# Quantised weight tiles two experts ahead of the mixture stage, and a pair of turned tiles in one PSUM bank

## The chip, the cores and the metric

The kernel runs on one core of a Trainium2 chip. The time is the time on the device in microseconds, the median of several runs. The kernel of before took 1076.08 us (three runs, 1073.92 to 1076.86).

## What is computed

The input x is 16 sequences of 128 rows of 512 numbers. Four layers follow each other, each added to its input:

```
x = x + attention_sigmoid(layernorm(x), ctx, ctx)        # stage A
x = x + mixture(layernorm(x), w_cls, bias, w_gate_up, w_down)   # stage B
x = x + attention_16_heads(layernorm(x), ctx, ctx)       # stage C
x = x + ffn(x, ternary(w_gate_up), ternary(w_proj))      # stage D
```

The mixture sends every row to some of 32 experts; expert e computes `silu(x @ gate) * (x @ up) @ down` on the rows that chose it, at most 256 of them, and each result is multiplied by the row's weight and added to the row. The last layer uses quantised weights: in every group of 64 numbers a bf16 weight w becomes -s, 0 or +s, with s the mean of |w| in the group.

```
scale = clip(mean(abs(w_g)), 1e-8);  q = clip(round(w_g / scale), -1, 1);  w_hat = q * scale
```

## The kernel before, in words

Stage A computes the first layer and the routing. Stage C and D are one later block. Between them lies stage B, the function `stage_b`, and the change touches only it. Each engine has its own program there, a loop over 32 steps (8 rounds of 4, `steps`), one for each expert, and semaphores hold the programs together. Stage B does two jobs at once: the 32 experts, and the quantising of the 48 weight tiles (128 x 512) of the last layer. An even expert has two tiles (one of gate/up, one of the projection, `proj` 1), an odd one a single tile. `load_first`, called in stage A, loads the first four experts' weights and the first four tiles.

The work of one expert e, in the order of the data:

- GpSimd gathers its rows (`gather`, L751, two halves of 128), four experts ahead of the expert whose results it adds.
- TensorE turns them (`turn`, L842), ScalarE copies them out of PSUM (`keep_x`, L806).
- TensorE computes gate and up (`gate_up`, L858), ScalarE the silu (L784), VectorE the product h (`multiply`, L916).
- TensorE multiplies by the down weights (`down`, L874), ScalarE (L823, semaphore y_kept[0]) and VectorE (L943, y_kept[1]) scale one half each, GpSimd adds the rows to the sums in DRAM (`add_rows`, L762).

An expert with more than 128 rows has a second half; TensorE does the extra matmuls in a branch on a value that it loads from SBUF (`both`). In the trace `x64` at L858 instead of `x32`, and `x8` at L874 instead of `x4`, are such experts.

The work of one tile t: SyncE loads it (L605); ScalarE makes a bf16 copy, absolute values and signs (`narrow`, L790 to L792, semaphore wb_ready); VectorE quantises in eight instructions (`quantise`, L921 to L930, out_ready); TensorE turns it in four transposes (`turn_tile`, L886, q_turned) into the first half of PSUM bank 7 (`turn_bank`); ScalarE copies it (`keep`, L798, q_kept); SyncE stores it (L707, L709).

The order of step i of before, engine by engine:

```
SyncE    load the tiles after those of i; load gate/up of i+4; store the tiles of i-1; load down of i+4
ScalarE  narrow tiles i; keep_x(i+2); silu(i+1); keep tiles i-1; y half 0 of i
TensorE  turn(i+2); gate_up(i+1); turn tiles i-1; down(i)
VectorE  quantise tiles i; multiply(i+1); y half 1 of i
GpSimd   gather(i+4); add_rows(i)
```

After the last step each of SyncE, ScalarE and TensorE still handles the tile of the last expert. In `turn_tile` TensorE waits until all tiles before have been copied by ScalarE (`wait_from(pe, q_kept, t.number)`), as there is one place to turn into. `down(i)` waits for h of i (h_ready) and until both halves of y of i-1 are out of their banks (y_kept). An engine's program is in order: whatever stands behind a wait waits too.

Of the kernel before, what the change touches and what calls it, by code (L numbers as in the profile page):

```python
# [7 lines left out]
BF16 = mybir.dt.bfloat16  # L8
# [5 lines left out]
P = 128  # L14
# [8 lines left out]
UNROLL = 4  # L23
# [594 lines left out]
def stage_b(nc, g, wgu_d, wdn_d, fgu_d, fpr_d):  # L618
# [17 lines left out]
    TILES = 6  # L636
    TILE_NO = (0, 2, 3, 5)

    with ExitStack() as st:
# [21 lines left out]
        y_bank = [g.psum[:, 5 + n, :] for n in range(NH)]  # L661
        turn_bank = g.psum[:, 7, 0:D // 2].bitcast(BF16).rearrange("p (b n) -> p b n", n=P)

# [23 lines left out]
        class Tile:  # L687


            def __init__(self, p, i, proj):  # L690
                self.p, self.i, self.proj = p, i, proj
                self.number = TILES * (p + i // UNROLL) + TILE_NO[i % UNROLL] + proj
                self.slot = 2 + i // 2 if proj else i % 2
                self.use = p if proj else 2 * p + i // 2
                self.before = self.number + 1 - (TILES if proj else TILES // 2)

        def tiles(p, i):
            return [Tile(p, i, proj) for proj in ((0, 1) if i % 2 == 0 else (0,))] if there(p, i) else []

        with nc.Block() as block:  # L700
            @block.sync
            def _(sp):
                def store(t):
# [4 lines left out]
                    else:  # L708
                        sp.dma_start(g.gate_up_q[:, UNROLL * t.p + t.i], wT[t.slot][:].rearrange("q (c n) -> q c n", c=NC))\  # L709
                            .then_inc(q_stored[t.slot], 16)  # L710

                for p, i in steps(sp):
                    for t in tiles(p, i):

                        ahead = 4 if t.proj else 2
                        if there(p, i + ahead):
                            sp.wait_ge(wb_ready, t.number + 1)
                            load_tile(g, sp, p, i + ahead, t.proj)
                    if there(p, i + 4):

                        sp.wait_ge(up_ready, UNROLL * p + i + 1)
                        load_gate_up(g, sp, p, i + 4)
                    for t in tiles(p, i - 1):
                        store(t)
                    if there(p, i + 4):
                        sp.wait_ge(y_ready, UNROLL * p + i + 1)
                        load_down(g, sp, p, i + 4)
                for t in tiles(NROUND - 1, UNROLL - 1):
                    store(t)
                for slot in range(4):  # L730
# [47 lines left out]
            def _(act):  # L778
# [15 lines left out]
                def keep(t):  # L794
                    act.wait_ge(q_turned, t.number + 1)

                    wait_from(act, q_stored[t.slot], 16 * t.use)
                    nc.scalar.copy(wT[t.slot][:].rearrange("p (b n) -> p b n", n=P), turn_bank).then_inc(q_kept, 1)  # L798

                def keep_x(p, j):  # L800
# [6 lines left out]
                    nc.scalar.copy(weight[:, e, :], xg[j % 2][:, :, D + e]).then_inc(weights_kept, 1)  # L807

                keep_x(0, 0)
                keep_x(0, 1)  # L810
                silu(0, 0)
                for p, i in steps(act):
                    for t in tiles(p, i):
                        narrow(t)
                    if there(p, i + 2):
                        keep_x(p, i + 2)
                    if there(p, i + 1):
                        silu(p, i + 1)
                    for t in tiles(p, i - 1):
                        keep(t)  # L820
                    act.wait_ge(y_ready, UNROLL * p + i + 1)
                    wait_from(act, added[i % 2], 16 * NH * (2 * p + i // 2))
                    nc.scalar.mul(y[i % 2][:, 0, :], y_bank[0], weight[:, UNROLL * p + i, 0:1]).then_inc(y_kept[0], 1)  # L823
                for t in tiles(NROUND - 1, UNROLL - 1):
                    keep(t)

            @block.tensor
            def _(pe):
# [50 lines left out]
                def turn_tile(t):  # L879
                    pe.wait_ge(out_ready, t.number + 1)  # L880

                    wait_from(pe, q_kept, t.number)
                    for b in range(D // P):

                        at = (b % 2) * 2 + b // 2 if t.proj else b
                        last = nc.tensor.transpose(turn_bank[:, at, :], out[t.slot][:, b * P:(b + 1) * P], ident_b[:])  # L886
                    last.then_inc(q_turned, 1)
# [6 lines left out]
                for p, i in steps(pe):  # L894
                    if there(p, i + 2):
                        turn(p, i + 2, both(pe, p, i + 2))
                    if there(p, i + 1):
                        gate_up(p, i + 1, both(pe, p, i + 1))
                    for t in tiles(p, i - 1):
                        turn_tile(t)  # L900
                    down(p, i, both(pe, p, i))
                for t in tiles(NROUND - 1, UNROLL - 1):
                    turn_tile(t)

            @block.vector
            def _(dve):
# [25 lines left out]
                for b in (up_bank[0], up_bank[1], y_bank[1]):  # L932
                    nc.vector.memset(b, 0.0).then_inc(banks_cleared, 1)
                multiply(0, 0)
                for p, i in steps(dve):
                    for t in tiles(p, i):
                        quantise(t)
# [608 lines left out]
```

## Time and profile before

| | |
|---|---|
| median of 3 runs | 1076.08 us (1073.92 to 1076.86) |
| the profiled execution | 1072.81 us, its span (first to last instruction) 1071.1 us |
| busy over the span | TensorE 87%, VectorE 68%, ScalarE 49%, GpSimd 27% |
| stage B | from about 229 us to about 533 us of the span |
| mean granted clock of TensorE | 0.936 of full speed |
| DMA | 125.17 MB, 117 GB/s over the span; 267 GB/s from 260 to 520 us |

Busy shares are means over stages with different limits; what bounds stage B is read from stage B. A bracket behind a row of the timeline, as `[0.77 <-ACT q_wT L798]`, says how long the engine was idle before it and what it waited for; "issue" is idle time for which the profile shows no releaser. A row that starts before the one above it has ended is overlapped with it, since matmuls are pipelined and their ends are modelled.

### The profile page before, as it was taken

The numbers are of one execution on the slowest core, as the hardware profiler recorded it, in microseconds if no ns is written. First come the engines' busy times: TensorE is split into PE (matmuls) and PEld (weight loads), VectorE is DVE, ScalarE is ACT, GpSimd is POOL, SyncE is SP. The second block draws the span as 40 slices with busy tenths as digits, with TensorE's granted clock in tenths as the row PEclk, the third lists the DMA queues.
The fourth block names the chain that finished last, engine by engine and source line by source line (L and its number), as shares of the span: only waits on it lengthen the run. The fifth ranks groups of instructions, "written<-read, shape, count | busy, mean of one in ns | idle before, by whom it ended". The sixth has DMA issues, their size and how long they took to land. (4 is left out here: it accounts for less than half of the span.)

```text
span 1071.1 us, 19249 instructions
## 1 busy us (share of the span) xinstructions
PE 934.0 (87%) x6485; PEld 772.4 (72%) x6485; DVE 725.0 (68%) x1634; ACT 527.0 (49%) x1333; POOL 293.4 (27%) x305
## 2 busy tenths in 40 slices
PE   6888888519988998898357999999999999999997
PEld 2444444308767776677147999999999999999996
DVE  2577776625788687877545766777777676877654
ACT  3344544314765566656263544556545455555322
POOL 1111111024666566654335510111111101111000
PEclk9899999758999999999765999999999999999999
DMA  3423337414999898987142400102020100200000
GB/s 102 130 100 100 122 108 254 163 30 142 275 318 291 254 322 251 319 269 209 39 165 90 147 2 30 51 2 80 2 80 1 54 27 2 79 2 21 1 21 20
DMA packets 85272, 125.17 MB, mean 117 GB/s; under 512 B 19030, under 2 KB 31382, under 8 KB 85168
## 3 DMA queue, kind: packets, MB, share of 16 engines
q1 hardware_dynamic: 70832, 113.76, 31.8%
q0 software_dynamic: 14336, 10.05, 4.7%
q8 instruction: 62, 1.02, 0.4%
q14 instruction: 42, 0.34, 0.1%
HBM read 108.20 MB, written 40.14 MB: 138 GB/s over the span
## 5 line engine op out<-in xcount | busy, mean ns | idle before, releaser
L858 PE MATMUL psum<-xT,w_gu 128*128 128x128 f32 x1216 | 144.4, 278 | 3.1 <-issue 2.9
L858 PEld LDWEIGHTS psum<-xT,w_gu 128*128 128x128 f32 x1216 | 140.5, 194 | 6.3 <-issue 5.9
L1299 PE MATMUL psum<-XT,w_gate 128*128 128x256 f32 x1024 | 136.5, 287 | 1.5 <-DVE XT L1427 1.5
L1299 PE MATMUL psum<-XT,w_up 128*128 128x256 f32 x1024 | 136.3, 286 | 0.0
L1299 PEld LDWEIGHTS psum<-XT,w_gate 128*128 128x128 f32 x1024 | 130.4, 193 | 4.7 <-issue 1.9
L762 POOL DMA_INDIRECT sums<-y,token_of x64 | 103.7, 1620 | 88.8 <-ACT y L823 47.6
L1299 PEld LDWEIGHTS psum<-XT,w_up 128*128 128x128 f32 x1024 | 126.7, 191 | 0.0
L1197 ACT ACTIVATE d_gate<-psum 128x512 f32<-128x512 f32 x64 | 38.2, 598 | 145.8 <-PE psum L1299 145.8
L1328 PE MATMUL psum<-w_proj,d_h_lo 128*128 128x512 f32 x256 | 104.3, 408 | 0.4 <-DVE d_h_lo L1448 0.4
L1328 PE MATMUL psum<-w_proj,d_h_hi 128*128 128x512 f32 x256 | 100.4, 392 | 0.0
L1181 ACT ACTIVATE att<-att,att_neg_max 128x128 f32<-128x128 f32 x240 | 93.2, 395 | 0.0
L874 PE MATMUL psum<-w_dn,h 128*128 128x512 f32 x152 | 76.0, 631 | 13.6 <-issue 9.6
L751 POOL DMA_INDIRECT xg<-routed_input,token_of x64 | 70.2, 1096 | 32.9 <-issue 20.4
L1398 DVE COPY attT<-psum 128x512 f32<-128x512 f32 x64 | 44.2, 691 | 48.4 <-PE psum L1275 48.4
L1283 PEld LDWEIGHTS psum<-c_ctx,attT 128*128 128x128 f32 x512 | 70.0, 209 | 1.1
L268 POOL TENSOR_TENSOR rstd<-veps,pow_half 128x1 f32<-128x1 f32 x32 | 21.2, 662 | 178.7 <-DVE veps L101 178.7
L366 PE MATMUL psum<-th,vT 128*128 128x512 f32 x128 | 69.8, 696 | 0.0
L1283 PE MATMUL psum<-c_ctx,attT 128*128 128x32 f32 x512 | 68.5, 281 | 0.0
L357 PE MATMUL psum<-ctx,xn 128*128 128x512 f32 x128 | 61.3, 622 | 0.1
L1121 POOL TENSOR_TENSOR o_rstd<-o_veps,pow_half 128x1 f32<-128x1 f32 x16 | 8.8, 549 | 173.4 <-DVE o_veps L101 173.4
L1328 PEld LDWEIGHTS psum<-w_proj,d_h_lo 128*128 128x128 f32 x256 | 48.2, 188 | 10.6 <-DVE d_h_lo L1448 0.8
L1432 DVE SCALAR_TENSOR_TENSOR d_gate<-d_gate,psum 128x512 f32<-128x512 f32 x64 | 43.5, 679 | 16.9 <-ACT d_gate L1197 16.9
(166 smaller groups left out, 1782.4 us busy)
## 6 DMA issues: line engine op xcount, KB each, us to landing
w_gu<-in_L_ffn_w_gate_up SPq DMA_DIRECT2D x32, 1024.0 KB, 9.5
w_dn<-in_L_ffn_w_down SPq DMA_DIRECT2D x32, 512.0 KB, 6.9
q_raw<-in_L_ffn_w_gate_up SPq DMA_DIRECT2D x32, 256.0 KB, 5.5
X<-in_x SPq DMA_DIRECT2D x16, 256.0 KB, 2.9
ctx<-in_ctx SPq DMA_DIRECT2D x16, 256.0 KB, 3.5
routed_input<-xr SPq DMA_DIRECT2D x16, 256.0 KB, 2.0
sums<-X SPq DMA_DIRECT2D x16, 256.0 KB, 2.4
sums<-zero_rows SPq DMA_DIRECT2D x16, 256.0 KB, 3.7
```

Source lines behind the costliest of these rows:

```text
L357: nc.tensor.matmul(score_bank[n % 2], xn[j % 2][:, n * P:(n + 1) * P], ctx[j % UNROLL][:], start=True, stop=True).then_inc(scores_done[n % ...
L366: last = nc.tensor.matmul(out_bank, vT[j % 2][:, n, :], th[j % 2][:, n, :], start=(n == 0), stop=(n == NC - 1))
L751: pool.indirect_dma_start(out=xg[s][:, n, :], out_offset=None, in_=g.routed_input, in_offset=bass.IndirectOffsetOnAxis(ap=g.token_of[:, e ...
L762: pool.indirect_dma_start(out=g.sums[s], out_offset=bass.IndirectOffsetOnAxis(ap=g.token_of[:, e * NH + n:e * NH + n + 1], axis=0), in_=y[ ...
L858: last = nc.tensor.matmul(bank[:, f, n * P:(n + 1) * P], w_gu[j % 4][:, c, (f0 + f) * P:(f0 + f + 1) * P], xT[j % 2][:, c, n * P:(n + 1) * ...
L874: last = nc.tensor.matmul(y_bank[n], h[i % 2][:, k, n * P:(n + 1) * P], w_dn[i][:, k, :], start=(k == 0), stop=(k == NI - 1))
L1181: last = nc.scalar.activation(att[s][:, r, c, :], att[s][:, r, c, :], ACT.Exp, bias=neg_top[s][:, r, c:c + 1], accum_out=total[s][:, r, c: ...
L1283: last = nc.tensor.matmul(out_bank[s][:, r, c, :], attT[s][r % 2][:, c, :], ctx[b % CTXS][:, head * HD:(head + 1) * HD], start=True, stop= ...
L1299: last = nc.tensor.matmul(bank[:, j, :], w[:, PAIR * p + j, c, :], x[:, c, :], start=(c == 0 and k == 0), stop=(c == NC - 1 and k == 1))
L1328: last = nc.tensor.matmul(proj_bank[t], hp[:, j, t * P:(t + 1) * P], w_proj[:, PAIR * p + j, :], start=(p == 0 and j == 0 and k == 0), sto ...
L1398: nc.vector.tensor_copy(attT[s][r % 2][:], score_bank[s][1 + r % 2]).then_inc(attT_kept[s], 1)
L1432: nc.vector.scalar_tensor_tensor(out=gate[:], in0=gate[:], scalar=1.0, in1=gate_bank, op0=ALU.add, op1=ALU.mult).then_inc(gate_ready, 1)
```

## The change

Three things change in `stage_b`, and nothing outside it.

1. Tiles are handled two experts earlier (`LEAD = 2`). Before the loop, ScalarE narrows and VectorE quantises the three tiles of experts 0 and 1, ahead of `keep_x(0, 0)` and of `multiply(0, 0)`; SyncE loads the tiles that follow them. In step i the tiles of i+2 are narrowed and quantised, and the tiles of i+1 are turned, kept and stored; step 0 turns, keeps and stores those of experts 0 and 1. The last two steps quantise nothing, the last step turns nothing, and the work behind the loop is gone.
2. Bank 7 is used in both halves: a gate/up tile goes to the first, a projection tile to the second.
3. TensorE turns the two tiles of an even expert one behind the other without a wait between them (it waits for the copies of all tiles before the pair). ScalarE waits until both are turned and then copies both.

```diff
+    LEAD = 2
-        turn_bank = g.psum[:, 7, 0:D // 2].bitcast(BF16).rearrange("p (b n) -> p b n", n=P)
+        turn_bank = [g.psum[:, 7, s * D // 2:(s + 1) * D // 2].bitcast(BF16).rearrange("p (b n) -> p b n", n=P) for s in range(2)]
...
                 self.number = TILES * (p + i // UNROLL) + TILE_NO[i % UNROLL] + proj
+                self.last = self.number + (i % 2 == 0 and not proj)
...
+        def tiles_turned(p, i):
+            return [t for j in range(0 if (p, i) == (0, 0) else LEAD - 1, LEAD) for t in tiles(p, i + j)]
...
 SyncE
+                for j in range(LEAD):
+                    for t in tiles(0, j):
+                        load_behind(t)
                 for p, i in steps(sp):
-                    for t in tiles(p, i):
+                    for t in tiles(p, i + LEAD):
+                        load_behind(t)
...
-                    for t in tiles(p, i - 1):
+                    for t in tiles_turned(p, i):
                         store(t)
-                for t in tiles(NROUND - 1, UNROLL - 1):
-                    store(t)
 ScalarE
                 def keep(t):
-                    act.wait_ge(q_turned, t.number + 1)
+                    act.wait_ge(q_turned, t.last + 1)
...
+                for j in range(LEAD):
+                    for t in tiles(0, j):
+                        narrow(t)
                 keep_x(0, 0)
...
-                    for t in tiles(p, i):
+                    for t in tiles(p, i + LEAD):
                         narrow(t)
...
-                    for t in tiles(p, i - 1):
+                    for t in tiles_turned(p, i):
                         keep(t)
 TensorE
                 def turn_tile(t):
                     pe.wait_ge(out_ready, t.number + 1)
-                    wait_from(pe, q_kept, t.number)
+                    wait_from(pe, q_kept, t.number - t.proj)
...
-                    for t in tiles(p, i - 1):
+                    for t in tiles_turned(p, i):
                         turn_tile(t)
                     down(p, i, both(pe, p, i))
-                for t in tiles(NROUND - 1, UNROLL - 1):
-                    turn_tile(t)
 VectorE
+                for j in range(LEAD):
+                    for t in tiles(0, j):
+                        quantise(t)
                 multiply(0, 0)
                 for p, i in steps(dve):
-                    for t in tiles(p, i):
+                    for t in tiles(p, i + LEAD):
                         quantise(t)
```

## Rows read from the trace of the kernel before

**Rows 1.** Stretches of stage B: PE, PEld, DVE, ACT, POOL busy; clock; DMA share; GB/s.
```profile
281.00:343.00 62.00, 54.69 (x375) 43.09 (x376) 54.52 (x111) 39.41 (x74) 42.28 (x31) 0.97 0.95 307
343.00:503.00 160.00, 142.55 (x1019) 114.81 (x1019) 123.44 (x253) 99.44 (x186) 97.61 (x71) 1.00 0.91 278
```

**Rows 2.** Timeline of TensorE, steps 18 and 19: start us, us, instruction, [idle before].
```profile
408.97 0.39 PE L886 MATMUL psum<-ident_b,q_out 128*128 128x128 bf16 x4
409.19 3.65 PE L874 MATMUL psum<-w_dn,h 128*128 128x512 f32 x8
...
413.12 3.74 PE L858 MATMUL psum<-xT,w_gu 128*128 128x128 f32 x32
416.69 0.39 PE L886 MATMUL psum<-ident_b,q_out 128*128 128x128 bf16 x4
417.84 0.39 PE L886 MATMUL psum<-ident_b,q_out 128*128 128x128 bf16 x4 [0.77 <-ACT q_wT L798]
419.01 1.98 PE L874 MATMUL psum<-w_dn,h 128*128 128x512 f32 x4 [0.78 <-issue]
```

**Rows 3.** Groups by line, 249 to 530 us: busy us, mean ns | idle before, releasers.
```profile
L751 POOL DMA_INDIRECT xg<-routed_input,token_of x56 | 61.9, 1105 | 25.6 <-issue 18.3 <-ACT b_weight L807 5.8 <-ACT y L823 1.5
...
L921 DVE TENSOR_REDUCE q_total<-q_size 128x8 f32<-128x512 bf16 x48 | 32.6, 680 | 14.2 <-ACT q_sign L792 14.0
...
L943 DVE TENSOR_SCALAR y<-psum,b_weight 128x512 f32<-128x512 f32 x32 | 23.9, 746 | 13.9 <-PE psum L874 13.9
...
L886 PE MATMUL psum<-ident_b,q_out 128*128 128x128 bf16 x192 | 19.0, 222 | 17.2 <-ACT q_wT L798 10.7 <-DVE q_out L930 6.5
...
L874 PE MATMUL psum<-w_dn,h 128*128 128x512 f32 x152 | 76.0, 631 | 13.6 <-issue 9.6 <-DVE y L943 4.0
```

**Rows 4.** Timeline of VectorE: y of experts 2, 6, 8 and 28, two tiles' beginnings.
```profile
280.21 0.75 DVE L943 TENSOR_SCALAR y<-psum,b_weight 128x512 f32<-128x512 f32 x1
...
311.59 0.74 DVE L943 TENSOR_SCALAR y<-psum,b_weight 128x512 f32<-128x512 f32 x1
...
318.01 0.68 DVE L921 TENSOR_REDUCE q_total<-q_size 128x8 f32<-128x512 bf16 x1
...
322.14 0.68 DVE L921 TENSOR_REDUCE q_total<-q_size 128x8 f32<-128x512 bf16 x1
...
327.05 0.74 DVE L943 TENSOR_SCALAR y<-psum,b_weight 128x512 f32<-128x512 f32 x1
...
503.12 0.74 DVE L943 TENSOR_SCALAR y<-psum,b_weight 128x512 f32<-128x512 f32 x1
```

**Rows 5.** Timeline of VectorE, the y of expert 25, which has two halves.
```profile
472.59 0.75 DVE L943 TENSOR_SCALAR y<-psum,b_weight 128x512 f32<-128x512 f32 x1 [3.04 <-PE psum L874]
```

**Rows 6.** Timeline of TensorE, the down of expert 3.
```profile
281.37 3.30 PE L874 MATMUL psum<-w_dn,h 128*128 128x512 f32 x4 [1.22 <-DVE y L943]
```

**Rows 7.** Timeline of TensorE, the turn of x of expert 11.
```profile
322.37 1.09 PE L842 MATMUL psum<-ident,xg 128*128 128x128 f32 x8 [0.65 <-DMA xg<-routed_input,token_of]
```

**Rows 8.** Timeline at the start: the first h, and the first down.
```profile
249.49 0.69 DVE L916 TENSOR_TENSOR h<-gate,psum 128x512 f32<-128x512 f32 x1 [17.75 <-PE psum L858]
...
256.79 1.88 PE L874 MATMUL psum<-w_dn,h 128*128 128x512 f32 x4
```

**Rows 9.** Timeline at the end: down of 30 and 31, last y, last addition.
```profile
510.01 1.94 PE L874 MATMUL psum<-w_dn,h 128*128 128x512 f32 x4
...
519.44 3.78 PE L874 MATMUL psum<-w_dn,h 128*128 128x512 f32 x4 [1.00 <-DVE y L943]
...
523.30 0.74 DVE L943 TENSOR_SCALAR y<-psum,b_weight 128x512 f32<-128x512 f32 x1
...
526.55 1.55 POOL L762 DMA_INDIRECT sums<-y,token_of  x1 [0.30 <-issue]
```

**Rows 10.** Timeline of GpSimd, an early gather beside an idle VectorE.
```profile
237.33 1.00 POOL L751 DMA_INDIRECT xg<-routed_input,token_of  x1 [0.30 <-issue]
```

**Rows 11.** Busy time (columns as in the first group) behind expert 3's down.
```profile
283.00:285.00 2.00, 2.00 (x5) 0.86 (x5) 1.70 (x5) 0.29 (x1) 1.57 (x2) 0.50 1.04 393
```

More of the change, by code:

```diff
@@ L697, in tiles @@
         def tiles(p, i):
+            p, i = p + i // UNROLL, i % UNROLL
             return [Tile(p, i, proj) for proj in ((0, 1) if i % 2 == 0 else (0,))] if there(p, i) else []
+        def tiles_turned(p, i):
+            return [t for j in range(0 if (p, i) == (0, 0) else LEAD - 1, LEAD) for t in tiles(p, i + j)]
         with nc.Block() as block:
@@ L710, in store, with load_behind @@
                             .then_inc(q_stored[t.slot], 16)
-                for p, i in steps(sp):
-                    for t in tiles(p, i):
[L715 to L718, printed above, removed]
+                def load_behind(t):
+                    ahead = 4 if t.proj else 2
+                    if there(t.p, t.i + ahead):
+                        sp.wait_ge(wb_ready, t.number + 1)
+                        load_tile(g, sp, t.p, t.i + ahead, t.proj)
+                for j in range(LEAD):
+                    for t in tiles(0, j):
+                        load_behind(t)
+                for p, i in steps(sp):
+                    for t in tiles(p, i + LEAD):
+                        load_behind(t)
                     if there(p, i + 4):
@@ L794, in keep @@
                 def keep(t):
-                    act.wait_ge(q_turned, t.number + 1)
+                    act.wait_ge(q_turned, t.last + 1)
                     wait_from(act, q_stored[t.slot], 16 * t.use)
-                    nc.scalar.copy(wT[t.slot][:].rearrange("p (b n) -> p b n", n=P), turn_bank).then_inc(q_kept, 1)
+                    nc.scalar.copy(wT[t.slot][:].rearrange("p (b n) -> p b n", n=P),
+                                   turn_bank[t.proj]).then_inc(q_kept, 1)
                 def keep_x(p, j):
@@ L823, in _ @@
                     nc.scalar.mul(y[i % 2][:, 0, :], y_bank[0], weight[:, UNROLL * p + i, 0:1]).then_inc(y_kept[0], 1)
-                for t in tiles(NROUND - 1, UNROLL - 1):
-                    keep(t)
             @block.tensor
@@ L880, in turn_tile @@
                     pe.wait_ge(out_ready, t.number + 1)
-                    wait_from(pe, q_kept, t.number)
+                    wait_from(pe, q_kept, t.number - t.proj)
                     for b in range(D // P):
                         at = (b % 2) * 2 + b // 2 if t.proj else b
-                        last = nc.tensor.transpose(turn_bank[:, at, :], out[t.slot][:, b * P:(b + 1) * P], ident_b[:])
+                        last = nc.tensor.transpose(turn_bank[t.proj][:, at, :], out[t.slot][:, b * P:(b + 1) * P], ident_b[:])
                     last.then_inc(q_turned, 1)
@@ L898, in _ @@
                         gate_up(p, i + 1, both(pe, p, i + 1))
-                    for t in tiles(p, i - 1):
+                    for t in tiles_turned(p, i):
                         turn_tile(t)
                     down(p, i, both(pe, p, i))
-                for t in tiles(NROUND - 1, UNROLL - 1):
-                    turn_tile(t)
             @block.vector
```

## The prediction

> **What bounds the kernel now.** Only stage B is touched, so I read the busy time by stretch first, then the groups by line, then the timelines of TensorE and VectorE. In stage B no engine is busy all the time: TensorE 142.6 of 160 us in the long stretch, VectorE 123.4, and VectorE has a short idle between any two of its quantising instructions that counts as neither [rows 1]. The timelines say more. TensorE's idle has a place: where it turns two tiles (odd steps). It turns the first, waits 0.77 us for ScalarE's copy, turns the second, and is idle again for 0.78 us before `down`, though h and the y banks have long been ready; from the first transpose to `down` are 419.01 - 416.69 = 2.32 us, where an even step takes 409.19 - 408.97 = 0.22 us [rows 2]. I read the second idle ("issue") as the sequencer's: it was held at the wait, so it could not load the value for `both` ahead of time. By line there are 10.7 us for the first kind and 9.6 us for the second [rows 3].
>
> VectorE's own pace: from y of expert 6 to y of expert 8 it has no wait, and the pair of experts (three tiles, two h, two y) takes 327.05 - 311.59 = 15.46 us, of which a tile is 322.14 - 318.01 = 4.13 us [rows 4]. I use 15.4 us a pair. TensorE's pace, without waits: gate and up 416.69 - 413.12 = 3.57 us, a down some 1.8 (the 1.98 us row, overlapped with its follower), a turn of x 0.44 (413.12 - 409.19 = 3.93 us for a doubled down and one turn), a turned tile 0.22 [rows 2]. That is 6.1 us an expert and 12.2 us a pair, 14.1 with the 1.9 us that two tiles cost too much. So for a pair of plain experts VectorE is the bound, before and after. TensorE is the bound only around an expert with two halves: everything is done twice, 3.57 + 1.8 + 0.44 = 5.8, I use 5.9 us more. Such a pair costs TensorE 12.2 + 5.9 + 1.9 = 20.0 us, VectorE 15.4. VectorE then waits for y (3.04 us in one case [rows 5]) and, as ScalarE narrows behind that same y, up to 1.5 us more for the tile. All of VectorE's waits of these two kinds are 13.9 + 14.2 = 28.1 us [rows 3]. There are six such experts: 1, 11, 14, 18, 25, 27.
>
> **The change part by part.** I count from the y of an expert on VectorE, as both engines meet there.
>
> Middle: from the y of 2 to that of 28, 503.12 - 280.21 = 222.9 us [rows 4], 13 pairs, five of the six doubled experts, and 22.5 of the 28.1 us of waits (the three before it have 1.3, 2.6 and 1.5 us). In this stretch each step holds the same work on every engine as before, only of later tiles; tile loads and stores keep their place behind the same instructions, and DMA bytes are the same. What goes is the 1.9 us of TensorE in each odd step. The floor is VectorE without a wait: 13 x 15.4 = 200.2 us, a gain of 22.7. The ceiling is no use of any lead: each doubled pair costs TensorE 18.1 us instead of 15.4, so 200.2 + 5 x 2.7 = 213.7 us, a gain of 9.2. In between I walked the steps: down of an odd expert starts 0.45 us behind the y of the even one before (0.41 in the case of 281.37, the y of 2 having ended at 280.96 [rows 4, 6]) or when TensorE gets there, whichever is later; then 6.1 us a step. TensorE gets ahead by up to 2 us in plain pairs, which serves the next doubled expert, unless that follows closely (25 and 27 do, 14 and 18 nearly). Of the 22.5 us of waits 8.2 are left in that walk; I take a gain of 14.3 us. The two copies of a pair now run back to back, 1.2 us, behind the second transpose; ScalarE's next task is the y of a `down` that needs 1.94 us more, which hides them. If it did not, some 0.5 us a pair would show.
>
> A gather is in that walk too. Expert 11's turn waited for its gather until 322.37, 10 us behind the end of the y of expert 6, behind which GpSimd issues it [rows 4, 7]. TensorE now comes to such a turn at 8 to 8.5 us, so it waits 1 to 1.5 us there. In plain pairs that stays below 15.4 us; I charge 1.1 us once (before expert 18), inside the 8.2.
>
> Start. VectorE waited 17.75 us for its first product at 249.49 [rows 8]. Three tiles at 4.2 us are 12.6 us; ScalarE has nothing to do before its first copy of x, some 8 us into the stage, and needs 1.6 us a tile, and the tiles were loaded in stage A, so the last is quantised at about 245 us, 4 us before it would hold anything up. If that cover were gone, each tile would cost its 4.2 us. In step 0 TensorE now turns all three tiles before the first `down`: 0.7 us, plus one wait for both copies with the sequencer's idle behind it, 0.77 + 0.58 + 0.8, plus up to 0.4 of order: `down` of 0 at 260.0 us instead of 256.79 [rows 8]. At `down` of 1 TensorE has made good 1.9 us of it. I charge 1.7 us. The bounds are 0 (VectorE makes good the rest) to 3.3 us.
>
> End. Before, VectorE quantised the last three tiles before the last h and y: `down` of 30 at 510.01, of 31 only at 519.44, held by VectorE and at half clock (3.78 instead of 1.94 us), y at 523.30, the last addition issued until 526.55 + 1.55 = 528.1 us [rows 9]. From y of 28 these are 25.0 us. After: y of 29 at +5.6, `down` of 30 at +6.8, its y at +8.8; `down` of 31 needs those y banks: +10.0, y at +12.0. GpSimd adds expert 30 until +13.1 and expert 31 (two of 1.6 us, 0.3 between) until +16.9 us. Gain 8.1 us; from 6 (if `down` of 31 is at half clock again) to 10.
>
> Sum: -14.3 + 1.7 - 8.1 = -20.7 us against the profiled execution of 1072.81 us: 1052.1 us. The median of the runs stands 3.3 us above that execution, so the timed value that I predict is 1076.08 - 20.7, about 1055 us.
>
> **A rule that speaks against it.** VectorE now works beside the first gathers, for which TensorE waits. A gather's issue took 1.00 us beside an idle VectorE [rows 10] and 1.105 us in the mean beside a busy one [rows 3], so the first four cost some 0.4 us more, within the bounds of the start. The Trainium skill (SBUF — State Buffer, "Who interferes with whom") says that a VectorE instruction in a two-port mode locks GpSimd out of writing its descriptors until it ends. By that, a gather could stand for whole tiles and the start cost several us more; this trace's mean of 1.105 us beside the same VectorE instructions speaks against it.
>
> **The rivals.**
> - *The transfers bound it* (chance 0.18). The DMA share is already 0.95 and 0.91 in the middle [rows 1], and a gather was late at the plain pace [rows 7]. Then the middle gains nothing and only start and end are left: -6.4 us, 1070. Against it: the stretch at 0.95 ran at 307 GB/s and at VectorE's pace; the faster middle asks for 278 x 222.9/208.6 = 297 GB/s.
> - *Everything is absorbed* (0.15): the lead covers all doubled experts: -22.7 + 1.7 - 8.1 = -29.1, about 1047 us.
> - *The clock, mildly* (0.12). Two short idles of TensorE become one longer one, in front of an odd `down`. Behind idles of 0.78 and 1.22 us the granted clock fell to 0.50, level 1.2 GHz, and `down` took 3.30 instead of 1.98 us, the turn 1.0 instead of 0.6 [rows 6, 11]: 1.7 us. In a plain pair that just fills TensorE's slack, and no lead is left: the middle gains 9.2 or somewhat less, about 1061 us.
> - *The clock, slower than before* (0.05): the same fall lasts through the next gate/up too, in plain pairs. TensorE's pair at 1.2 GHz would take 24.4 us, 9 more than VectorE's. From three such pairs (27 us against the gain of 20.7) the kernel is slower; four give 1076 - 20.7 + 36 = 1091 us. Against it: the only fall in the middle ended within about 4 us [rows 11].
> - *It doesn't do what it says* (0.04): the second tile of a pair comes late from VectorE, so the wait only changes its name (6.5 us of `<-DVE q_out` are there before [rows 3]), the sequencer is again held in front of `both`, and just the end is gained: 1069 us.
>
> The page "TensorE: Matmul & The Clock Gate" of the Trainium skill (Part 1) has the clock fall to half after idle; its level agrees with the 0.50 here, and the mild case is what it would give.
>
> **How the numbers follow.** The forecast has 0.46 with its own range of 1050 to 1061 us. The range for 8 in 10 reaches down to full absorption, 1047, and up to where the middle gains next to nothing, 1068: 1046 to 1068 us. A measurement of this kernel can tell 0.3%, 3.2 us. Faster by more takes the forecast, absorption, the mild clock and nearly all of the two 1070 cases, 0.90; within 0.3%: 0.05, the rest of those; slower: 0.05.
>
> **What would show it.** L886 without a wait for q_wT except once in step 0, and the "issue" before L874 gone in odd steps near doubled experts; there `down` starts about 0.5 us behind the first transpose. VectorE's waits before L921 and L943 together some 8 to 14 us instead of 28. VectorE without q instructions behind the y of 29; stage B's last addition about 20 us earlier. Wrong if VectorE waits as much as before, if gather waits before L842 go beyond 5 us, if the granted clock in the middle falls well under 0.97, or if y of 1 comes over 4 us later than 268.4 us.

## The result

The changed kernel takes 1055.64 us (median of 4 runs, 1055.08 to 1057.17) against 1075.26 us before (1073.92 to 1076.86): a ratio of 0.9824, 95% interval 0.9808 to 0.9841. The forecast was 1055 us. The profiled execution took 1055.08 us with a span of 1053.4 us, 17.7 us less than the profiled one of before.

Stage B is cut here into three parts by rows that every kernel has: from `token_of` (L570, the last work of stage A) to the y of expert 2 on VectorE; from there to the y of expert 28; from there to the end of the last addition on GpSimd.

| us | before | forecast | changed | difference |
|---|---|---|---|---|
| start | 51.10 | +1.7 | 53.07 | +1.97 |
| middle | 222.91 | -14.3 | 209.23 | -13.68 |
| end | 24.98 | -8.1 | 17.34 | -7.64 |
| stage B | 298.99 | -20.7 | 279.64 | -19.35 |
| last addition to the end of the span | 543.00 | 0 | 545.36 | +2.36 |

(Spans differ by 17.7 us where these two lines give 16.99, as stage A ended 0.7 us earlier in the profile of the changed kernel.)

**TensorE at a pair.** The same place as [rows 2], steps 18 and 19 in the timeline of the changed kernel's TensorE (start us, us, instruction, idle before it). L871 is gate/up, L887 down, L899 the turned tiles, L855 the turn of x.

```profile
402.35 0.39 PE L899 MATMUL psum<-ident_b,q_out 128*128 128x128 bf16 x4
402.57 3.65 PE L887 MATMUL psum<-w_dn,h 128*128 128x512 f32 x8
406.06 0.60 PE L855 MATMUL psum<-ident,xg 128*128 128x128 f32 x4
406.50 3.74 PE L871 MATMUL psum<-xT,w_gu 128*128 128x128 f32 x32
410.07 0.61 PE L899 MATMUL psum<-ident_b,q_out 128*128 128x128 bf16 x8
410.88 1.98 PE L887 MATMUL psum<-w_dn,h 128*128 128x512 f32 x4 [0.20 <-issue]
```

The eight transposes are one group of 0.61 us, and `down` follows 410.88 - 410.07 = 0.81 us behind the first of them; it was 2.32 us. (It starts here 0.42 us behind the end of VectorE's y, at 410.46; the forecast had 0.45 us for this step.)

**The waits by line**, 249 to 530 us, as [rows 3]: busy us, mean ns | idle before, releasers.

```profile
L887 PE MATMUL psum<-w_dn,h 128*128 128x512 f32 x152 | 74.2, 618 | 6.4 <-DVE y L957 5.2 <-issue 1.3
...
L762 POOL DMA_INDIRECT xg<-routed_input,token_of x56 | 61.7, 1102 | 23.2 <-issue 16.9 <-ACT b_weight L819 5.0 <-ACT y L838 1.2
...
L932 DVE TENSOR_REDUCE q_total<-q_size 128x8 f32<-128x512 bf16 x45 | 30.5, 678 | 10.8 <-ACT q_sign L803 10.8
...
L957 DVE TENSOR_SCALAR y<-psum,b_weight 128x512 f32<-128x512 f32 x32 | 23.9, 746 | 8.9 <-PE psum L887 8.9
...
L855 PE MATMUL psum<-ident,xg 128*128 128x128 f32 x136 | 20.3, 279 | 5.8 <-DMA xg<-routed_input,token_of 5.8
...
L899 PE MATMUL psum<-ident_b,q_out 128*128 128x128 bf16 x192 | 16.3, 219 | 1.9 <-ACT q_wT L809 1.3 <-DVE q_out L941 0.6
```

TensorE's wait for ScalarE's copy is down from 10.7 to 1.3 us (once, in step 0), the "issue" in front of `down` from 9.6 to 1.3. In their place are waits for VectorE's y, 5.2 instead of 4.0 us, and for late gathers, 5.8 instead of 1.8 us. VectorE's two waits (for the narrowed tile and for `down`) are 19.7 us instead of 28.1, 3.8 of them behind the last tile, where nothing is left to hide them. In the middle alone they are 11.2 us instead of 22.5.

**The stretches**, as [rows 1] (PE, PEld, DVE, ACT, POOL busy; clock; DMA share; GB/s):

```profile
281.00:343.00 62.00, 54.02 (x384) 42.86 (x385) 55.52 (x114) 40.93 (x77) 44.57 (x32) 1.00 0.99 323
343.00:490.00 147.00, 140.68 (x1015) 113.56 (x1013) 121.08 (x250) 97.95 (x184) 98.00 (x71) 1.00 0.96 296
```

In the stretch without doubled experts VectorE is the busiest engine (55.5 of 62 us, and small gaps between the eight instructions of each tile); where the doubled experts lie, TensorE is busy 95.7% of the time, before 89.1%. The granted clock in both is 1.00, the upper level (2.4 GHz).

**The end**, as [rows 9]: down of 30 and 31, y of 31, the last addition.

```profile
497.47 1.97 PE L887 MATMUL psum<-w_dn,h 128*128 128x512 f32 x4
...
500.68 1.98 PE L887 MATMUL psum<-w_dn,h 128*128 128x512 f32 x4 [1.24 <-DVE y L957]
...
502.70 0.75 DVE L957 TENSOR_SCALAR y<-psum,b_weight 128x512 f32<-128x512 f32 x1 [2.47 <-PE psum L887]
...
506.49 1.55 POOL L773 DMA_INDIRECT sums<-y,token_of  x1 [0.30 <-issue]
```

`down` of 31 starts 3.2 us behind that of 30, not 9.4, and takes 1.98 us (3.78 before). The four additions of 30 and 31 now follow each other on GpSimd with only 0.30 us between them, so the queue of additions ends the stage.

### The profile page after: what moved, and what is told of

Its sections match the earlier page's. It is cut to its first block, busy times and chain, and to the rows that moved or that the text cites. A ratio compares the mean times of both kernels' runs of the same rounds, so it can differ in the third digit from the quotient of the medians.

```text
span 1053.4 us, 19248 instructions
## 1 busy us (share of the span) xinstructions
PE 932.2 (88%) x6485; PEld 772.4 (73%) x6485; DVE 722.9 (69%) x1634; ACT 526.7 (50%) x1333; POOL 296.8 (28%) x305
## 4 chain that ended last, share of the span: by engine, by line
PE 48%; ACT 1%; DVE 1%; DMA 0%; issue 0%; DVEq 0%; SPq 0%; POOL 0%; ACTq 0%
PE psum L1313 24%; PE psum L1342 11%; PE psum L1297 6%; PE psum L1289 3%; PE psum L1253 2%; PE psum L1279 2%; PE psum L1378 1%; DMA rows<-sums 0%; ACT att L1189 0%; ACT d_work L1195 0%; ACT L1195 0%; ACT XT L1205 0%; SPq L1080 0%; DVE x_rows L1480 0%; DVE XT L1441 0%
## 5 line engine op out<-in xcount | busy, mean ns | idle before, releaser
L871 PE MATMUL psum<-xT,w_gu 128*128 128x128 f32 x1216 | 143.4, 277 | 5.3 <-issue 5.0
L871 PEld LDWEIGHTS psum<-xT,w_gu 128*128 128x128 f32 x1216 | 139.3, 193 | 9.2 <-issue 9.0
L773 POOL DMA_INDIRECT sums<-y,token_of x64 | 106.3, 1661 | 68.9 <-ACT y L838 36.6
L887 PE MATMUL psum<-w_dn,h 128*128 128x512 f32 x152 | 74.2, 618 | 6.4 <-DVE y L957 5.2
L1177 ACT COPY kT<-psum 128x512 f32<-128x512 f32 x16 | 9.4, 586 | 94.1 <-PE psum L1253 90.1
```

Of the source, the lines that this page charges most:

```text
L773: pool.indirect_dma_start(out=g.sums[s], out_offset=bass.IndirectOffsetOnAxis(ap=g.token_of[:, e * NH + n:e * NH + n + 1], axis=0), in_=y[ ...
L871: last = nc.tensor.matmul(bank[:, f, n * P:(n + 1) * P], w_gu[j % 4][:, c, (f0 + f) * P:(f0 + f + 1) * P], xT[j % 2][:, c, n * P:(n + 1) * ...
L887: last = nc.tensor.matmul(y_bank[n], h[i % 2][:, k, n * P:(n + 1) * P], w_dn[i][:, k, :], start=(k == 0), stop=(k == NI - 1))
```

## The experiments

All are compared with the kernel before on the same chip, and cut into the same three parts. The changed kernel ran once more beside some of them: 1056.92 us, ratio 0.9855 (0.9824 to 0.9885), parts 53.35, 208.66 and 17.33 us.

> The changed kernel unchanged, beside the next three on one chip. Expected within 0.3% of its 1055.6 us; middle 209 us (y of expert 2 to y of 28), end 17.3 us, and from the last addition to the end of the span 543 to 546 us, longer where the granted clock of the first 40 us of stage C is 0.50 than where it is 0.58.

Its parts are those of the first profile within 0.6 us, so two profiles of one kernel can differ by that much.

| kernel | median us | ratio, 95% interval | start | middle | end | B |
|---|---|---|---|---|---|---|
| before | - | 1 | 51.10 | 222.91 | 24.98 | 298.99 |
| lead only | 1069.48 | 0.9959 (0.9936 to 0.9982) | 55.26 | 222.55 | 17.33 | 295.14 |
| pair only | 1058.00 | 0.9838 (0.9763 to 0.9913) | 48.38 | 207.71 | 24.99 | 281.08 |
| value ahead, on before | 1065.91 | 0.9895 (0.9821 to 0.9969) | 50.44 | 217.13 | 25.00 | 292.57 |
| changed, first run | 1055.64 | 0.9824 (0.9808 to 0.9841) | 53.07 | 209.23 | 17.34 | 279.64 |
| changed, again | 1056.92 | 0.9855 (0.9824 to 0.9885) | 53.35 | 208.66 | 17.33 | 279.34 |
| first pair early, on changed | 1052.31 | 0.9765 (0.9672 to 0.9859) | 48.95 | 210.22 | 17.34 | 276.51 |
| half of gate/up loads, on changed | 1053.92 | 0.9813 (0.9792 to 0.9833) | 53.37 | 207.32 | 17.33 | 278.02 |
| narrow early, on changed | 1057.79 | 0.9860 (0.9824 to 0.9895) | 51.68 | 213.76 | 17.36 | 282.80 |
| gather first, on changed | 1074.86 | 1.0009 (0.9990 to 1.0028) | 53.48 | 227.03 | 17.33 | 297.84 |

**One part of the change at a time: the lead only.**

```diff
-                    act.wait_ge(q_turned, t.last + 1)
+                    act.wait_ge(q_turned, t.number + 1)
...
-                                   turn_bank[t.proj]).then_inc(q_kept, 1)
+                                   turn_bank[0]).then_inc(q_kept, 1)
...
-                    wait_from(pe, q_kept, t.number - t.proj)
+                    wait_from(pe, q_kept, t.number)
...
-                        last = nc.tensor.transpose(turn_bank[t.proj][:, at, :], ...
+                        last = nc.tensor.transpose(turn_bank[0][:, at, :], ...
```

> The changed kernel, but with one place to turn into and one copy between the two tiles of a pair, as before. My theory: the middle of stage B (y of expert 2 to y of 28) takes as long as before, 222 to 224 us instead of the changed kernel's 209, since only the wait inside the pair made it longer; the end (y of 28 to the last addition) keeps the changed kernel's 17 us instead of 25; the start costs 3 to 4 us, as nothing makes it good. Sum: 3 to 6 us faster than before, 1070 to 1073 us. Rival: the earlier quantising is what relieves the middle, and the time is near the changed kernel's 1056 us.

Measured against the profile of before: start +4.16, middle -0.36, end -7.65 us, and 1069.5 us, within half a us of the expected range on the fast side. The rival is out: the lead does nothing for the middle. What it brings is the end, and it pays at the start. TensorE's timeline in its step 0 shows the price, two waits in a row and the idle named issue:

```profile
256.62 0.39 PE L899 MATMUL psum<-ident_b,q_out 128*128 128x128 bf16 x4
257.77 0.38 PE L899 MATMUL psum<-ident_b,q_out 128*128 128x128 bf16 x4 [0.77 <-ACT q_wT L809]
258.92 0.38 PE L899 MATMUL psum<-ident_b,q_out 128*128 128x128 bf16 x4 [0.77 <-ACT q_wT L809]
259.96 2.83 PE L887 MATMUL psum<-w_dn,h 128*128 128x512 f32 x3 [0.66 <-issue]
```

**The pair only**, on the kernel before (`keep` and `turn_tile` as in the change, two halves, tiles in their old steps):

```diff
-        turn_bank = g.psum[:, 7, 0:D // 2]...
+        turn_bank = [g.psum[:, 7, s * D // 2:(s + 1) * D // 2]... for s in range(2)]
...
+                self.last = self.number + (i % 2 == 0 and not proj)
...
-                    act.wait_ge(q_turned, t.number + 1)
+                    act.wait_ge(q_turned, t.last + 1)
...
-                    wait_from(pe, q_kept, t.number)
+                    wait_from(pe, q_kept, t.number - t.proj)
...
```

> The kernel before with only the two halves of the bank and the pair turned without a wait, tiles in their old steps. My theory: the middle falls to 208 to 211 us, the start gains about 1.4 us (the wait in step 1 goes and nothing is added in step 0), the end keeps its 24 to 25 us: 14 to 17 us faster than before, 1058 to 1061 us. Rival (the lead is needed): the middle stays above 218 us and the time above 1068.

Measured: start -2.72 (nearly twice the expected 1.4 us), middle -15.20, end unchanged to 0.01 us. The middle is wholly the pair's, the end wholly the lead's. The parts do not quite add: -17.9 and -3.9 are -21.8 us, both together -19.35. Of the remainder 0.5 us is at the start (+1.44 from the sum, +1.97 measured) and 1.9 us in the middle (-15.56 and -13.68). Against the pair alone the changed kernel's middle is 1.5 us longer, 1.1 of it from the y of 10 to that of 14, around two doubled experts. Its second profile is only 0.95 us longer there, so part of this is what two profiles differ by; the rest has no shown cause.

**What the idle named issue was.** On the kernel before, only this:

```diff
+                    more = both(pe, p, i)
                     for t in tiles(p, i - 1):
                         turn_tile(t)
-                    down(p, i, both(pe, p, i))
+                    down(p, i, more)
```

> The kernel before, where only the value for the branch of down is loaded ahead of the turned tiles instead of behind them. My theory (the idle of 0.8 us named issue is that load, held up by the wait): that idle in front of down goes in odd steps, TensorE saves 0.8 of its 1.9 us a pair, and the middle gains 4 to 8 us: 1067 to 1071 us. Rival (the idle is down's own start behind a stopped queue, its waits and its branch): the idle of 0.8 stays and the time is that of before within 1.5 us.

Its TensorE in step 19:

```profile
411.19 0.39 PE L886 MATMUL psum<-ident_b,q_out 128*128 128x128 bf16 x4
412.34 0.38 PE L886 MATMUL psum<-ident_b,q_out 128*128 128x128 bf16 x4 [0.77 <-ACT q_wT L798]
412.84 1.55 PE L874 MATMUL psum<-w_dn,h 128*128 128x512 f32 x3
```

The wait for the copy stands (10.7 us in sum, as before), the idle behind it is gone ("issue" in front of `down` 1.3 us, before 9.6): `down` starts 0.50 us behind the second tile's first transpose, in [rows 2] 419.01 - 417.84 = 1.17 us. The middle fell by 5.78 us. So the idle was the load of the branch's value, which the sequencer could not do while it was held at the wait; 5.8 of the pair's 15.2 us are had by moving one line. The time is 1 us under the expected range.

**The cost of step 0.** On the changed kernel, the first pair is turned, kept and stored ahead of the loops:

```diff
         def tiles_turned(p, i):
-            return [t for j in range(0 if (p, i) == (0, 0) else LEAD - 1, LEAD) for t in tiles(p, i + j)]
+            return tiles(p, i + LEAD - 1)
...
                 turn(0, 0, both(pe, 0, 0))
+                for t in tiles(0, 0):
+                    turn_tile(t)
                 turn(0, 1, both(pe, 0, 1))
...
```

> The changed kernel with the first pair turned, kept and stored ahead of the turn of expert 1's rows, in TensorE's wait for that gather (2.57 us), so that step 0 turns one tile like every even step. My theory: down of expert 0 starts 1.8 to 2.5 us earlier, and y of expert 2 is 1 to 2 us earlier; everything behind is the same: 1 to 2 us faster than the changed kernel, 1053.5 to 1055 us. Rival: at half clock the eight transposes and ScalarE's two copies come between the turns and gate/up of expert 0 and push them back by as much: no gain.

The timeline of its TensorE:

```profile
238.70 1.12 PE L859 MATMUL psum<-ident,xg 128*128 128x128 f32 x4 [10.06 <-DMA xg<-routed_input,token_of]
239.61 1.08 PE L903 MATMUL psum<-ident_b,q_out 128*128 128x128 bf16 x8
242.99 1.96 PE L859 MATMUL psum<-ident,xg 128*128 128x128 f32 x8 [2.30 <-DMA xg<-routed_input,token_of]
```

The eight transposes lie in the wait for expert 1's gather. The start is 48.95 us, 4.1 to 4.4 less than in the changed kernel's two profiles, more than the 1 to 2 expected; of it 1.0 to 1.6 us are lost again in the middle (210.22). One of its four executions took 3711 us and was left out of the ratio, which rests on the other three; what that was is not known. The profile is of one of these three. Stage B by the profile is 3 us shorter than in the changed kernel. By the intervals of the ratio the two can't be told apart.

**Is VectorE the bound now?** On the changed kernel the second half of y goes to ScalarE, 32 instructions of 0.75 us off VectorE:

```diff
                     nc.scalar.mul(y[i % 2][:, 0, :], y_bank[0], weight[:, UNROLL * p + i, 0:1]).then_inc(y_kept[0], 1)
+                    nc.scalar.mul(y[i % 2][:, 1, :], y_bank[1], weight[:, UNROLL * p + i, 1:2]).then_inc(y_kept[1], 1)
...
-                    nc.vector.tensor_scalar(y[i % 2][:, 1, :], y_bank[1], weight[:, UNROLL * p + i, 1:2], None,
-                                            ALU.mult).then_inc(y_kept[1], 1)
```

> The changed kernel with the second half of y scaled by ScalarE instead of VectorE (32 instructions of 0.75 us). My theory (VectorE's 15.3 us a pair bound the middle now): VectorE's pair falls by 1.3 us to 14.0, and the middle from 209 to between 192 and 203 us, as TensorE with 12.2 us and 5.9 more for a doubled expert soon bounds; the whole 8 to 16 us faster than the changed kernel, 1040 to 1048 us. Rival (the transfers bound the middle, their share is 0.96 to 0.99): the middle stays above 206 us, and TensorE waits for gathers what VectorE no longer takes. Second rival (ScalarE's longer chain, y, y, narrow, bounds doubled pairs): VectorE's waits for the narrowed tile rise above 15 us and the gain is under 5 us.

Measured: 1052.77 us, ratio 0.9813 (0.9783 to 0.9843), 4 us below the changed kernel beside it, so half of the lower end of what I expected. From the h of expert 2 to that of 29 it takes 218.48 us, the changed kernel 220.84. A plain pair (h of 3 to h of 5) went from 15.16 to 14.49 us, not to 14.0; the pairs with a doubled expert stayed where they were or grew. What holds them is seen in a timeline of ScalarE and VectorE around the y of a plain odd expert:

```profile
299.92 0.69 ACT L838 ACTIVATE y<-psum,b_weight 128x512 f32<-128x512 f32 x1 [1.64 <-PE psum L888]
...
300.51 0.68 ACT L839 ACTIVATE y<-psum,b_weight 128x512 f32<-128x512 f32 x1
...
301.08 0.62 ACT L801 CAST q_wb<-q_raw 128x512 bf16<-128x512 f32 x1
...
302.12 0.62 ACT L803 ACTIVATE q_sign<-q_raw 128x512 bf16<-128x512 f32 x1
...
302.77 0.69 DVE L933 TENSOR_REDUCE q_total<-q_size 128x8 f32<-128x512 bf16 x1 [0.73 <-ACT q_sign L803]
```

It is a ring over three engines: `down`, y, y, narrow, two tiles, h, `down`. VectorE's waits for narrowed tiles rose from 10.8 to 32.0 us. The second rival was right. VectorE did bound plain pairs, but only by some 0.7 us over this ring.

**Are the transfers the bound?** On the changed kernel only half of each gate/up weight is loaded from expert 4 on; the other half of the matmuls works with what an earlier expert left there.

```diff
-                        load_gate_up(g, sp, p, i + 4)
+                        sp.dma_start(g.w_gu[i % 4][:, 0:2], g.wgu_d[UNROLL * p + i + 4].rearrange("(c q) f -> q c f", q=P)[:, 0:2]).then_inc(g.w_gu_in[i % 4], 16)
```

> The changed kernel, but from expert 4 on only half of the gate and up weights is loaded (0.5 MB less of some 2.4 MB of traffic an expert; the experts compute with stale weights in the other half). My theory (VectorE bounds, transfers are hidden but for late gathers): gathers land earlier, TensorE's waits for them (4.6 us in 5 within the stage) mostly go, but the middle falls by 0 to 3 us only. Rival (the transfers bound it): the middle falls by more than 8 us.

Its stretches and TensorE's wait for gathers (a row of the waits: us in total, times, longest):

```profile
281.00:343.00 62.00, 55.31 (x388) 43.66 (x387) 55.04 (x114) 40.20 (x76) 43.62 (x32) 0.97 0.82 251
343.00:490.00 147.00, 141.06 (x1023) 114.58 (x1022) 123.60 (x255) 98.39 (x186) 98.86 (x71) 1.00 0.83 237
```
```profile
PE psum L855 <- DMA xg<-routed_input,token_of: 1.5, 2, 1.2
```

The changed kernel beside it has a DMA share of 1.00 and 0.97 in these stretches, at 327 and 296 GB/s. With 0.82 and 0.83 the middle is 1.3 us shorter than its 208.66, and the waits for gathers fell from 5.3 to 1.5 us. So a share of 1.00 was a loaded system here, not the bound. The rival that I gave 0.18 is out.

**Three edits together**: y on ScalarE, the first pair early, and the value for the branches of gate/up loaded ahead of the turn of x.

```diff
+                    nxt = both(pe, p, i + 1) if there(p, i + 1) else None
                     if there(p, i + 2):
                         turn(p, i + 2, both(pe, p, i + 2))
...
-                        gate_up(p, i + 1, both(pe, p, i + 1))
+                        gate_up(p, i + 1, nxt)
...
```

> The changed kernel with three edits together: the second half of y on ScalarE, the first pair of tiles turned early (as in the run of first_early), and the value for the branches of gate/up loaded ahead of the turn of x, so that it isn't loaded behind a wait for a gather. My theory: the gains of the first two add (8 to 16 us and 3), and the last takes some of the 5.0 us of idle named issue in front of gate/up, of which up to 3 us count where TensorE bounds: 1036 to 1045 us. Rival: late gathers eat the last, and it is not below the sum of the first two.

Measured: 1051.04 us, 0.9772 (0.9722 to 0.9822); stage B 273.37 us, 6.0 less than the changed kernel beside it. The idle before gate/up is gone (5.2 us in the kernel with y on ScalarE), but h of 2 to h of 29 is 218.97 us: the early value brought nothing there. The time is 6 us over the expected range, and as the rival had it, not below the sum of the first two. Gathers took part of it: TensorE waits for them 4.4 us, with y on ScalarE alone 3.1. Whether they took all of it is not shown.

**Narrowing ahead of y**, on the changed kernel and then on the three edits:

```diff
+                for t in tiles(0, LEAD):
+                    narrow(t)
                 for p, i in steps(act):
-                    for t in tiles(p, i + LEAD):
-                        narrow(t)
...
                         keep(t)
+                    for t in tiles(p, i + LEAD + 1):
+                        narrow(t)
                     act.wait_ge(y_ready, UNROLL * p + i + 1)
```

> The changed kernel, where ScalarE narrows the next step's tiles ahead of its y instead of behind it. My theory: VectorE's waits for the narrowed tile (10.8 us in 8) hang on y, since narrow stands behind it, and come only behind a late doubled expert; with the new order they fall under 3 us, and as the pair behind each of them is bound by VectorE, the middle (y of 2 to y of 28) falls from 208.7 to between 202 and 206 us: 1050 to 1054 us beside the changed kernel's 1056.9. Rival (TensorE bounds those stretches, and the wait was slack): the middle stays above 207.5 us. A price in both: y comes up to 1.3 us later where two tiles are narrowed ahead of it.

> The kernel with y on ScalarE, the first pair turned early and the gate/up value ahead, with the narrowing ahead of y as well. There VectorE waited 31.6 us for narrowed tiles: a ring down, y, y, narrow, two tiles, h, down of 14.5 us a plain pair. My theory: with the narrowing out of that ring, a plain pair takes 13.6 to 14.0 us (VectorE: three tiles of 4.2 and two h), h of 2 to h of 29 falls from 219 to 210 to 214 us: 1042 to 1046 us. Rival (gathers or TensorE hold it): plain pairs stay at 14.4 us or more and the time above 1048.

Both theories fell. In the first, VectorE's waits for narrowed tiles are gone from the list of its waits (10.9 us in the changed kernel's second profile, to which this one is compared), as meant, and the middle grew from 208.66 to 213.76 us. The timeline around the `down` of expert 15, ScalarE and TensorE:

```profile
378.16 0.64 ACT L802 ACTIVATE q_size<-q_raw 128x512 bf16<-128x512 f32 x1
...
380.25 0.62 ACT L803 ACTIVATE q_sign<-q_raw 128x512 bf16<-128x512 f32 x1
...
380.77 0.68 ACT L840 ACTIVATE y<-psum,b_weight 128x512 f32<-128x512 f32 x1
...
381.08 1.09 PE L857 MATMUL psum<-ident,xg 128*128 128x128 f32 x8 [2.67 <-DMA xg<-routed_input,token_of]
```

`down` began at 376.48 us, so y was ready for ScalarE at some 378.5; it came 2.3 us later, behind two narrowed tiles. GpSimd's addition waits for y and the next gather stands behind the additions; TensorE waited 11.2 us for gathers instead of 5.3 (2.67 in one), VectorE's y 20.1 instead of 7.8 us for TensorE. TensorE's clock fell as well, and how much of the loss that makes is not shown: the granted clock was 0.94 and 0.97 from 281 to 343 and from 343 to 490 us (1.00 and 0.99 in the changed kernel), 0.50 from 383 to 385 us behind the wait of 2.67 us, and gate/up was busy for 145.3 us instead of 140.5. With all four edits it is 1051.21 us, 0.9798 (0.9765 to 0.9832), no better than three: five of the thirteen pairs from the h of 3 did fall to 13.8 to 14.4 us (h of 3 to 5: 13.79), but the others were long (15.9 to 20.8 us), with 15.1 us of waits for gathers on TensorE.

**Gathers ahead of additions**, on the changed kernel and on the four edits:

```diff
-                for j in range(4):
+                for j in range(5):
                     gather(0, j)
                 for p, i in steps(pool):
-                    if there(p, i + 4):
-                        gather(p, i + 4)
+                    if there(p, i + 5):
+                        gather(p, i + 5)
                     add_rows(p, i)
```

> The changed kernel, where GpSimd gathers the rows of expert i+5 ahead of adding those of expert i (before: i+4), so that a gather no longer stands behind two additions. My theory: a gather is issued some 3 us earlier, TensorE's waits for gathers (5.8 us in 6, some with idle before gate/up behind them) go under 2 us; in the changed kernel they lie mostly in VectorE's slack, so the middle (y of 2 to y of 28, 208.7 us) falls by 1 to 4 us only: 1053 to 1056 us. Rival (earlier gathers push the additions, and ScalarE and VectorE wait for them before y): the middle grows by 1 us or more.

> The kernel of the four edits together (y on ScalarE, first pair early, gate/up value ahead, narrowing ahead of y) with the same earlier gathers. There TensorE waited 15.1 us for gathers in 8, as y, and with it the additions and the gathers behind them, came later. My theory: those waits fall under 4 us, h of 2 to h of 29 falls from 220.6 to 206 to 214 us, and the time to 1037 to 1046 us. Rival (the late gathers only stood in slack, TensorE's own work of 12.2 and 18.1 us a pair bounds): 219 us and 1050 us stay.

On the changed kernel it lost all that the change had won: ratio 1.0009 (0.9990 to 1.0028), middle 227.03 us. TensorE's wait for gathers did all but vanish (0.4 us), but the list of waits of this kernel is led by two others:

```profile
POOL xg L762 <- ACT b_weight L819: 70.0, 15, 10.8
ACT y L838 <- DMA sums<-y,token_of: 55.5, 14, 6.4
```

GpSimd now stands in front of gather i+5 until ScalarE has copied the weights of expert i+3, and additions that are ready wait behind it; ScalarE's y of i+2 needs the buffer that the addition of i frees, and the narrowing waits behind that y. The rival was right, at 18 us instead of "1 us or more". With the four edits the same order is no loss: 1048.41 us, 0.9780 (0.9742 to 0.9817), and in the profile the shortest stage B of all, 268.51 us, with h of 2 to h of 29 in 214.03 us, at the upper edge of what was expected; the time is outside my range by 2 us. ScalarE, which narrows ahead of y there, waits 28.4 us for additions instead of 55.5. The profile is that of the fastest of its four executions, 1042.80 us, 5.6 us below their median. They lie between 1042.8 and 1054.2 us, so that by the intervals it can't be told from the three edits (1051.04) or from the first pair early alone (1052.31).

## Why the prediction was right

- **The bound read from the trace.** Right: the two idles of a pair on TensorE as the only thing that the middle gives, and VectorE as the floor of plain pairs. VectorE's pair was sized at 15.4 us and is 15.15 to 15.2 (plain pairs, y to y). That the idle named issue was the sequencer's load was argued; the value loaded ahead showed it.
- **The middle.** -14.3 forecast, -13.7 measured, -15.2 with the pair alone. The mechanism was right, and that the size came out within 0.6 us is partly luck. The walk had 8.2 us of VectorE's waits left; the trace has 11.2, and 209.2 - 13 x 15.2 = 11.6 us above VectorE's own pace. So the absorption was taken some 3 us too good, and the floor of 13 x 15.4 was 2.6 us too high; the two errors cancel.
- **Two signs that the prediction named did not come as it said.** VectorE's waits before L921 and L943 (now L932 and L957) are 19.7 us, not 8 to 14. And TensorE's waits for gathers are 5.8 us, beyond the 5 us that were to mean "wrong" (5.3 us in the changed kernel's second profile). Late gathers were the reason that was under-weighed: the one wait that was charged (1.1 us) became six. They lay mostly in slack: with half of the gate/up loads 1.5 us of them were left, and the middle was only 1.3 us shorter, so the sign was set too tight.
- **The start.** +1.7 forecast, +1.97 measured, here too by two errors. The cover held: the third tile was quantised at 243.6 us, VectorE then waited 4.65 us for its first product. From `token_of` to the first `down` are 258.63 - 228.40 = 30.23 us, where the forecast had 260.0 - 229.11 = 30.89. But this `down` took 3.47 us instead of 1.88:

```profile
255.52 0.61 PE L899 MATMUL psum<-ident_b,q_out 128*128 128x128 bf16 x8
257.38 0.38 PE L899 MATMUL psum<-ident_b,q_out 128*128 128x128 bf16 x4 [1.25 <-ACT q_wT L809]
258.63 3.47 PE L887 MATMUL psum<-w_dn,h 128*128 128x512 f32 x4 [0.86 <-issue]
```

The mean granted clock from 258.63 to 262.10 us, during this `down`, was 0.55, so almost all of it ran at the lower level (1.2 GHz), behind idles of 1.25 and 0.86 us; in the profile of before it was 1.00. The second profile has the same, 3.64 us behind the same idles. This is the fall of which the mild clock rival spoke, in step 0 and not in the plain pairs. A wait that the forecast did not have stands beside it: VectorE, at the end of its first tile in step 0, waited 3.42 us until TensorE had turned the first pair:

```profile
255.94 0.43 DVE L941 TENSOR_TENSOR q_out<-q_wb,q_over 128x512 bf16<-128x512 bf16 x1 [3.42 <-PE psum L899]
```

The buffer of a quantised tile is free again only when the tile has been turned. VectorE's h of 1 was done before the late first `down` ended, so no run shows that this wait cost anything by itself; in the kernel with the first pair early both are gone.

- **The gathers beside VectorE.** The first two were issued in 1.70 and 1.19 us, the next two in 1.00, together 0.6 us more than in the profile of before; with the first pair early it is the same (1.70, 1.20, 1.00, 1.00). The Trainium skill (SBUF — State Buffer, "Who interferes with whom") has VectorE, in a two-port mode, lock GpSimd out for a whole instruction. The effect here, whatever made it, has the size of 0.6 us in four gathers and is no stall of several us; no run shows that it was this lock.
- **The end.** -8.1 forecast, -7.64 measured, and the lead alone gives -7.65. The order of events is as forecast, y of 31 at +12.0 us from y of 28. The last addition ended at +17.3 instead of +16.9: the additions of expert 30 ended at +13.6, not at +13.1, and those of expert 31 took 3.7 us, as forecast.
- **Behind stage B** the forecast had no term, and the profile has +2.36 us. The first 40 us of stage C ran at a mean granted clock of 0.50 against 0.59 in the profile of before:

```profile
508.00:548.00 40.00, 20.93 (x140) 18.85 (x141) 15.03 (x29) 19.99 (x77) 11.58 (x18) 0.50 0.36 121
```

In the other twelve profiles that stretch had 0.50 to 0.54 and the rest of the span took 543.9 to 545.7 us, whatever stage B was, the kernels with nothing but one line moved included. The profile of before is the odd one, and its 543.0 us the shortest. That this is chance of the one profile fits the timed medians, which differ by 19.6 us, close to the 19.35 of stage B. It isn't shown. (1055 us was forecast from a gain of 20.7 us and a time of before of 1076.08 us; they came out as 19.6 and 1075.26, so the time met is again closer than its terms.)

- **The chances.** Full absorption and bounding transfers are both out, the latter by experiment. The clock rivals named a real thing at the wrong place: from 281 to 490 us the changed kernel has idles of TensorE of 1.0 to 1.3 us in one piece, and the granted clock is 1.00.

## What to carry to other kernels

A wait on TensorE in front of work that needs a loaded register cost twice here: the wait (0.77 us), and the load that the sequencer could have done meanwhile (0.6 to 0.9 us). Load such values ahead of the wait, and let two short producer steps share a bank so that one wait serves both. Look at which engine's program the last stretch of a stage follows, and move what is independent of it (here the quantising) to the front, into a wait that exists anyway.

In a ring of engines each with an ordered program, giving one of them less to do brought what the next ring allowed and no more: 24 us off VectorE gave 4. And an edit that removes exactly the wait that it aims at can still lose, when something else stands behind what it delays: here y, the additions and the gathers behind y. Read who stands behind an instruction before its order is changed.

## What the runs showed that was not expected

- Moving a gather ahead of an addition that is ready cost 18 us, as GpSimd was held 70.0 us in front of gathers.
- TensorE's granted clock fell in one place and not in another that looks like it. It was 0.55 during the first `down` of the changed kernel, behind idles of 1.25 and 0.86 us with 0.4 us of transposes between them. It was 1.00 from 281 to 285 us around the `down` of expert 3 (1.98 us), behind idles of 0.28 and 1.21 us; at this `down` the kernel before had idles of 0.78 and 1.22 us and took 3.30 us [rows 6, 11].
- A DMA share of 1.00 at 327 GB/s and one of 0.82 at 251 GB/s (281 to 343 us) went with middles of 208.7 and 207.3 us.
